# Two-layer image block on 8 cores: inner taps' sum left in PSUM, pooled tail spread ahead of the weighing, norm guard on GpSimd, one tail tap on TensorE

## What was changed

Four things. The guard of the squared norms (a maximum with a tiny number) moves from VectorE to GpSimd, which now does it with the power after its fifth product instead of its seventh. One tail tap moves from VectorE (24 to 23) to TensorE (12 to 13); GpSimd's 13 products are of other taps. VectorE adds its half of the inner sum into TensorE's PSUM bank and multiplies from there, where before the sum went to SBUF. The spreading of the pooled tail stands ahead of the weighing in TensorE's program, in the bank that VectorE's sums used, so it waits for the eighth inner tap.

```diff
--- before.py
+++ after.py
@@ -43,7 +43,7 @@
 QR, TC = HR // 2, W + 2
 SR, SC = HR + 6, W + 6
 
-V_TAPS, N_G = 24, 13
+V_TAPS, N_G = 23, 13
 NV_INNER = 4
 V_LAST1 = (V_TAPS - 2) // 2 * 2 + 1
 G_TAPS = list(range(V_TAPS, V_TAPS + N_G))
@@ -351,8 +351,8 @@
         ps.add((3,), [("edges",)])
         ps.add((4,), [("pool",), ("gram",)])
         ps.add((1, 5), [("vt", j) for j in range(4)] + [("qkt", b) for b in range(8)] + [("lp", 0, 0), ("lp", 0, 1)])
-        ps.add((4,), [("lp", 1)])
         ps.add((2, 0), [("sums", 0), ("sums", 1)])
+        ps.place[("lp", 1)] = ps.place[("sums", 0)]
         ps.add((3,), [("gt",)])
         ps.add((6, 7, 5), [("y", 0), ("y", 1), ("y", "tail")])
 
@@ -493,7 +493,7 @@
             sy.wait_ge(y_stored, 16 * n)
 
         N_LATE = 5
-        INV_AFTER = 6
+        INV_AFTER = 4
 
         @block.gpsimd
         def _(gp):
@@ -587,7 +587,9 @@
                 gp.tensor_tensor(acc, acc, products[n % RING], ALU.add).then_inc(products_added, 1)
                 if n == INV_AFTER:
 
-                    gp.wait_ge(var_ready, 15)
+                    gp.wait_ge(sq_ready, 3)
+                    chain.done(gp.tensor_scalar(ssq[:, :], ssq[:, :], NORM_EPS * NORM_EPS, None, ALU.max))
+                    chain.wait()
                     gp.tensor_tensor(inv[:, :], ssq[:, :], neg_half[:, 0:3], ALU.pow).then_inc(inv_ready, 1)
 
         @block.tensor
@@ -1002,8 +1004,9 @@
             edge_taps(hp, sums)
             gram(hp)
             spread_pooled()
+            pe.wait_ge(taps_i, 2 * NV_INNER)
+            spread_tail()
             weigh_projection()
-            spread_tail()
 
             tail_terms = lambda hf: tail_w[:, hf, :], lambda hf: tails[:, hf, :]
             terms = lambda hf: wps[:, 0, :], lambda hf: hpd[:, HR * hf:HR * hf + HR, :]
@@ -1598,8 +1601,6 @@
             tail_taps(0, POOL_AT)
             dve.tensor_tensor(pooled[:, :], ps.wait_full(dve, ("pool",))[0:NPOOL, 0:C], chmask[:, :], ALU.mult).then_inc(ps.freed(("pool",)), 1)
             tail_taps(POOL_AT, SQUARES_AT)
-            dve.wait_ge(sq_ready, 3)
-            dve.tensor_scalar(ssq[:, :], ssq[:, :], NORM_EPS * NORM_EPS, None, ALU.max).then_inc(var_ready, 1)
             tail_taps(SQUARES_AT, V_TAPS)
 
             for i in range(2):
@@ -1617,13 +1618,13 @@
             for hf in HALVES:
                 rows, use = slice(HR * hf, HR * hf + HR), ("hp", hf)
                 bank = ps.wait_full(dve, use)
-                dve.tensor_tensor(hpd[:, rows, :], image(bank[:, :]), hpd[:, rows, :], ALU.add).then_inc(ps.freed(use), 1)
-                ps.wait_taken(dve, use)
-                chain.done(dve.scalar_tensor_tensor(hpd[:, rows, :], hpd[:, rows, :], inv[:, 0:1], img[Q0][:, rows, :], ALU.mult, ALU.mult))
+                chain.done(dve.tensor_tensor(image(bank[:, :]), image(bank[:, :]), hpd[:, rows, :], ALU.add))
+                chain.wait()
+                dve.scalar_tensor_tensor(hpd[:, rows, :], image(bank[:, :]), inv[:, 0:1], img[Q0][:, rows, :], ALU.mult, ALU.mult).then_inc(ps.freed(use), 1)
             attention_weights()
-            chain.wait()
             for hf in HALVES:
                 rows, use = slice(HR * hf, HR * hf + HR), ("lp", 0, hf)
+                ps.wait_taken(dve, ("hp", hf))
                 bank = ps.wait_full(dve, use)
                 dve.scalar_tensor_tensor(hpd[:, rows, :], image(bank[:, :]), 0.0, hpd[:, rows, :], ALU.max, ALU.add).then_inc(ps.freed(use), 1)
```

## The computation

```python
qkv = dwconv(einsum("bchw,oc->bohw", xn, w_qkv), w_dw, None, 1)     # 3x3 depthwise
q, k, v = split(qkv, 3, axis=1)
qn = q / maximum(norm(q), 1e-12)
kn = k / maximum(norm(k), 1e-12)
attn = relu(einsum("bhcn,bhdn->bhcd", qn, kn) * temperature)
# four groups of channels pooled to 1, 3, 5, 7 squared, resized back linearly
LP = relu(concatenate(lp_parts, axis=1))
HP = concatenate([dwconv(v[:, :72], conv3_w, conv3_b, 1),
                  dwconv(v[:, 72:144], conv5_w, conv5_b, 2),
                  dwconv(v[:, 144:], conv7_w, conv7_b, 3)], axis=1)
out = HEAD_DIM ** -0.5 * einsum("bhcd,bhdn->bhcn", attn, v) + (qn * HP + LP)
x = x + einsum("bchw,oc->bohw", out, w_proj)
```

## Where the time went without the edit

| what | value |
|---|---|
| time, median of 3 runs | 187.76 us (187.37 to 189.91) |
| time of the profiled execution | 188.0 us |
| its span, slowest core (core 7) | 186.0 us |
| spans of cores 0 to 7 | 180.2, 180.1, 184.1, 180.8, 181.1, 183.7, 181.0, 186.0 us |
| mean granted TensorE clock of cores 0 to 7 | 0.996, 1.000, 0.991, 0.998, 1.000, 0.991, 1.000, 0.972 |
| busy on core 7: PE, DVE, ACT, POOL | 90%, 77%, 54%, 42% |

### Its profile

The page is one execution under the profiler, slowest core; times in us unless marked ns, Lnnn a source line. Parts: engine busy times, 40 slices in busy tenths (PEclk is TensorE's granted clock), DMA queues, the critical chain, the costliest instruction groups (busy, mean ns, idle before and its releaser), DMA issues. The chain is left out here.

```text
span 186.0 us, 3733 instructions; the slowest of 8 cores (180.1 to 186.0 us)
## 1 busy us (share of the span) xinstructions
PE 166.5 (90%) x1392; PEld 119.4 (64%) x1392; DVE 143.6 (77%) x334; ACT 100.7 (54%) x215; POOL 78.7 (42%) x142
## 2 busy tenths in 40 slices
PE   0289989999998999999989899899999999959991
PEld 0275668799887988886877788674676335733230
DVE  0639948499989899697866839999999999994123
ACT  2075384537964967161003865697989948823000
POOL 8111699901603040007004600049999889820000
PEclk9999999999999999999999999999999999985599
DMA  6999200000000000000000000201178000000005
GB/s 148 275 320 299 73 2 4 5 0 4 4 0 4 0 0 4 2 0 0 0 4 0 0 0 0 66 5 28 36 177 173 0 0 4 0 0 0 0 0 169
DMA packets 2627, 8.38 MB, mean 45 GB/s; under 512 B 393, under 2 KB 542, under 8 KB 2610
## 3 DMA queue, kind: packets, MB, share of 16 engines
q1 hardware_dynamic: 2610, 8.15, 16.2%
HBM read 5.17 MB, written 0.79 MB: 32 GB/s over the span
## 5 line engine op out<-in xcount | busy, mean ns | idle before, releaser
L596 PE MATMUL bank<-first_constants 128*128 128x128 f32 x94 | 14.0, 301 | 8.1 <-DMA first_constants<-in_first 8.1
L526 POOL TENSOR_TENSOR rs<-ve,neg_half 128x2 f32<-128x2 f32 x12 | 8.5, 706 | 23.7 <-DVE ve L1318 23.2
L577 POOL TENSOR_TENSOR image<-image,h 128x512 f32<-128x512 f32 x8 | 10.8, 1366 | 17.8 <-ACT h L1189 17.8
L596 PEld LDWEIGHTS bank<-first_constants 128*128 128x128 f32 x94 | 12.7, 211 | 8.7 <-DMA first_constants<-in_first 8.1
L1545 DVE SCALAR_TENSOR_TENSOR bank<-vt_padded,first_constants,bank 128x512 f32<-128x512 f32 x21 | 14.1, 746 | 0.0
L1107 ACT ACTIVATE hid<-bank,bias 128x512 f32<-128x512 f32 x12 | 8.1, 685 | 8.3 <-PE bank L596 8.1
L1523 DVE SCALAR_TENSOR_TENSOR image<-raw,first_constants,image 128x512 f32<-128x512 f32 x16 | 11.8, 809 | 0.1
L577 POOL TENSOR_TENSOR image<-image,hp 128x512 f32<-128x512 f32 x8 | 10.0, 1266 | 0.0
L587 POOL TENSOR_TENSOR hp_tail<-hp_tail,h 128x512 f32<-128x512 f32 x7 | 9.5, 1353 | 0.9
L596 PE MATMUL bank<-both,w1s 128*128 128x512 f32 x24 | 9.3, 390 | 0.0
L1027 ACT ACTIVATE h<-X,gnb,grs 128x512 f32<-128x512 f32 x2 | 1.5, 808 | 14.5 <-POOL gnb L519 14.5
(11 more groups left out here) (277 smaller groups left out, 530.9 us busy)
## 6 DMA issues: line engine op xcount, KB each, us to landing
late_constants<-in_late SPq DMA_DIRECT2D x1, 996.0 KB
w_in<-in_w SPq DMA_DIRECT2D x1, 768.0 KB, 10.5
wqkv_in<-in_wqkv SPq DMA_DIRECT2D x1, 704.0 KB, 8.4
wl_in<-in_wl SPq DMA_DIRECT2D x1, 640.0 KB, 12.2
v_edges<-v_padded SPq DMA_DIRECT2D x2, 315.0 KB, 5.6
v_edges<-v_padded SPq DMA_DIRECT2D x2, 288.0 KB, 4.6
X<-in_x SPq DMA_DIRECT2D x1, 512.0 KB, 5.2
out_y<-X SPq DMA_DIRECT2D x2, 256.0 KB, 2.5
```

The source lines that it names most:

```text
L526: chain.done(gp.tensor_tensor(rs[:, h, own], ve[:, h, own], neg_half[:, own], ALU.pow))
L577: gp.tensor_tensor(dst, dst, image(products[n % RING]), ALU.add).then_inc(taps_kq, 1)
L596: return pe.matmul(dst, lhsT, rhs, start=start, stop=stop, skip_group_check=True)
```

## A guess before measuring

TensorE's last fifth was to set the end: each core saves its idle time less 0.2 us, core 7 also the slow clock's cost. Slowest span near 180.7 plus 2 us makes 182.5 us, range 180.8 to 185.6.

## Measured

New time over old: 0.9759, so faster.

| | before | after |
|---|---|---|
| time, median of 4 runs | 187.89 us (187.37 to 189.91) | 183.11 us (182.92 to 183.62) |
| profiled execution, its slowest core's span | 188.0 us, 186.0 us | 182.92 us, 180.9 us |
| spans of cores 0 to 7 | 180.2, 180.1, 184.1, 180.8, 181.1, 183.7, 181.0, 186.0 us | 179.4, 180.1, 179.0, 180.9, 180.3, 180.7, 180.0, 180.1 us |
| granted clock, lowest core | 0.972 | 0.996 |

The ratio after to before is 0.9759, interval 0.9725 to 0.9792: faster. Some executions of any kernel here run some per cent longer, with one core or one die at a lower granted clock, and the ratios leave them out while the medians keep them.

The account below looks back on a forecast made before the run.

Parts of the forecast that it names:

- the clock at 1.4, 0.9 and 2.3 us: Core 7's last stage: what the slow clock cost and would be saved in the weighing, the spreading and the next terms.
- the clock falls after the long idle time: Core 7's weighing: after 2.06 us idle the granted clock falls to 0.50, and matmuls take 3.10 against 1.69 us.
- VectorE's relief: VectorE ahead of the attention weights: guard, one tap and cheaper multiplies together save some 2.7 us.
- the guard of the squared norms 1.2 us: VectorE ahead of the attention weights: moving the guard away takes about 1.2 us off VectorE.
- The multiplies: VectorE's two multiplies: each loses 0.4 to 0.5 us, taking 0.69 instead of 1.18.
- The weights' time: Attention weights on VectorE: they wait for the gram matrix instead and come near 163.8 us instead of 166.2.
- a later sum of VectorE: GpSimd's guard delays its adds by under 1 us, which VectorE's later sum has room for.
- The tap: Tail tap moved between engines: takes 0.7 us off VectorE and adds 0.2 us to TensorE.
- core 2 as the slowest: End of the span: core 2, 1.3 us later than core 0 at this stage, would be slowest, near 180.7 us.
- the 182.5 us forecast: Whole kernel: core 2's span near 180.7 plus 2 us between span and time; range 180.8 to 185.6 us.

Follow-up runs that it names:

- the first four experiments: Kernel before with idle time filled, 1.0093, or guard alone on GpSimd, 1.0014; changed kernel with six extra multiplies, 1.0145, or tail tap back on VectorE, 185.14 to 189.70 us.

## Review

### Why the prediction was right, with two terms mis-sized and one wait missed

**Main cause: TensorE no longer idles 2.06 us ahead of the weighing, so the clock no longer falls.** Core 7 set the time before, with a span of 186.0 us, and went to 180.1. By its timeline the weighing went from 3.10 to 1.72 us, the matmuls behind it from 5.30 to 2.99, and the spreading of the pooled tail from 1.92 to 1.0: 4.6 us that the clock of 0.50 had cost. The rest is the chain: 2.06 us of idle time saved (the spreading fills half of it, and the earlier weights the other half), less 0.44 us for the moved tap and 0.2 us for reaching the tail taps later. That adds up to 6.0 us, against 5.9 measured. The prediction put the clock at 1.4, 0.9 and 2.3 us, and these held.

**That the idle time brings the clock down rests on traces and on one pair of runs.** On core 7 before the change the clock had begun to fall (0.90 between 164 and 166 us) while TensorE still waited for the weights. With six extra multiplies on VectorE in the changed kernel the idle time came back: three cores with 2.4 us fell (weighings of 2.96, 2.37 and 3.10 us), five with 1.2 us did not (1.69). With the same late weights and five filling matmuls, on another chip, the idle time was 1.3 us at most, all eight weighings took 1.70 to 1.72 us, and the rest of core 0's work took 14.2 us instead of 15.8. In the traces of the kernel before on two chips eight cores had 2.06 to 2.08 us, and three of them fell; in all traces together no core with 1.3 us or less did. One execution without a trace speaks against a safe limit there: with the filling matmuls one core of one execution in 11 stood at 187.3 us with a clock of 0.980. The Trainium skill, "TensorE: Matmul & The Clock Gate", section "Part 1: The HAM clock gate", says that the half rate is the default, that activity lifts it, and that the point at which it is lifted varies from run to run since the hardware's view of activity is not tied to the kernel's start. If a fall goes by the same rule, one idle time can fall well on one core and badly on another, and the three of eight would fit; no run here tests it. Open too is why a fall was short on some cores (1.5 to 1.7 us lost) and long on core 7 (4.6 us), which set the time: no trace with the idle time put back has a long one.

**What the prediction took for granted.** It said that the clock falls after the long idle time. In the profile that it read, cores 4 and 6 had the same 2.06 to 2.07 us and kept the clock, with weighings of 1.69 us. So the fall is a chance and not a certainty, and that the gain came out at 2.4% is partly luck: the change was measured on the chip where the kernel before took 187.37 us or more in all four executions.

**How much of it is the chain.** On another chip the ratio was 0.994 (0.988 to 0.9995), against 0.976 where the change was first measured. There a single core fell to a clock of 0.973, with a span of 185.9 us or more, in 11 of 27 executions of the kernel before, which the ratio leaves out, and in none of 10 of the changed one. Seven of the 16 that it keeps have a core at 0.991 as slowest or beside it, like cores 2 and 5 in the first profile with their short falls. So the 2.4% is not a property of the code alone, and the 0.6% or 1.1 us (0.05 to 1.2%) is the chain and some short falls together. In the traces, on cores whose clock did not fall, the stage from the first tail tap to the matmuls behind the weighing took 35.3 to 35.6 us before where the guard was short and 36.8 to 36.9 where it was long, and takes 35.2 to 35.3 with the change: 0.1 to 0.4 us and 1.6 us saved.

**VectorE's relief: right in sum, partly for another reason.** It was forecast at 2.7 us, and on core 7 VectorE came to the weights 2.5 us sooner, though the stage began 0.2 us later. The prediction gave the guard of the squared norms 1.2 us of VectorE's time. That is a wait: on the first chip the guard took 0.15 us on three cores and 1.26 to 1.28 on five, where it came 0.02 to 0.04 us behind the start of a GpSimd add and ended with it. In the two traces of the kernel before, the eight cores with the long guard are the eight with 2.06 to 2.08 us of idle time, and the eight others had 0.61 to 0.92. With the guard alone moved to GpSimd all eight cores had 0.56 to 0.97 us and the time stayed (ratio 1.0014, 0.9991 to 1.0036), but that was on a chip where a trace with the guard still on VectorE had guards of 0.16 to 0.96 us and weights just as early; so no run shows the long idle time going away by this step alone. The Trainium skill, "SBUF — State Buffer", section "SBUF: two separate sides", says that VectorE and GpSimd share a port pair, that a VectorE instruction in a two-port mode, or one with two SBUF inputs beside a GpSimd instruction that reads SBUF, has to have it, and that whoever starts first holds it for the whole instruction; the long guards, which end with the add, agree. The multiplies took 0.75 us from PSUM instead of 1.18, as forecast, and here too the difference is time beside GpSimd: a multiply of the same shape from SBUF took 0.75 us once GpSimd was done.

**The weights' time was missed, without cost.** They were to come near 163.8 us and came at 165.18 on core 7. The prediction let GpSimd's delayed adds meet only a later sum of VectorE, which did have room. It overlooked that the last add would meet the weights: it now runs from 163.60 to 164.86, and the maximum of the weights, which took 0.23 us before, is held until it ends and takes 1.08. That is 0.85 of the 1.4 us; the rest is the gram matrix, which TensorE left 0.6 us later than before (162.94 against 162.32). The spreading covers it with 0.6 us to spare.

**The tap was mis-sized.** It was to add 0.2 us to TensorE and adds 0.44: twelve taps took 5.41 us and thirteen 5.85, and with the tap put back on VectorE the weighing began 0.43 us sooner, with no idle time. In the timeline, where neighbouring rows of one tile are 0.22 us apart, such a step is half a tap. The prediction also named core 2 as the slowest, near 180.7 us, since it had reached the stage late in one trace. It ended at 179.0, and core 3, which reached the tail taps at 133.03 us, was slowest with 180.9; in the four executions cores 3, 7, 2 and 7 were slowest, at 180.9 to 181.6. So the span of the slowest core was met without the reason given for it. The tap's 0.24 us is part of what lies between the 182.5 us forecast and the 183.1 measured; the rest is within the spread of the executions (182.92 to 183.62).

**What the parts are worth.** The order alone (the pooled tail spread ahead of the weighing, nothing else changed) gave 0.9953 (0.9913 to 0.9994) beside 0.9939 (0.9883 to 0.9995) for the whole change on the same chip, too close to tell apart. The stage tells more: with the order alone it took 34.8 to 34.9 us, or 35.9 on the two cores that kept 1.06 us of idle time; with the whole change 35.2 to 35.3 on all; and with the whole change but for the moved tap 34.8 on seven cores and 35.3 on one, which waited for a DMA. So the order saves most where the guard is short, the other parts take off the rest where it is long, and the tap on TensorE only costs. Whether the order alone would have kept the clock on the first chip was not tried there; on the other, none of its 10 executions had a single core at 0.973.

### What to carry to other kernels

Look at the span and the granted clock of every core before costing a change: if the slowest core has the same program and a lower clock in one stage, ask what TensorE waited for just ahead of it, and move work that is ready into that wait before shortening the work behind it. Ask as well which cores had the same wait and kept the clock, since a gain that hangs on the clock can differ from chip to chip. Where a GpSimd instruction of over a microsecond runs beside VectorE, a tiny SBUF instruction can cost its full length (0.15 and 1.28 us here), so tiny ones belong elsewhere or where GpSimd is idle. Size a moved piece of work by the whole stage divided by its count, not by neighbouring rows of a merged timeline.

### What the runs showed of the hardware that was not expected

- The same instruction of 128x3 numbers took 0.15 or 1.28 us, with less than 0.05 us between the two cases in its start against another engine's add, and TensorE's idle time was 1.15 us longer with the long one.
- An idle time of 2.06 us is at the edge: it brought the clock down on three of eight cores, while 2.4 us did on three of three. What decides it on a core is open, and so is how long the clock stays down.
- On the chip of the first four experiments cores 4 to 7 had a granted clock of 0.82 to 0.83 in the stage of the dense taps (118 to 134 us), where all eight cores had 1.00 on the chip on which the change was measured. With the guard alone moved they reached the tail taps 1.8 to 2.6 us after core 0, and so they set the end and hid a gain of the last stage.
- With the half-filled idle time one execution of 11 had a single core at 187.3 us with a clock of 0.980. It has no trace here, so idle time near 1.3 us can't be called safe.
